# Cross-attention step of a decoder layer: which engine makes the row maxima, the variance sums and the q·w_q term

## What was changed

The product of q with w_q is no longer made by two matmuls against a tile of 128 equal columns of w_q. Pool multiplies the transposed context by w_q and adds the two halves (`weigh_q`, one batch per step), and one matmul against ones spreads the sum. The maxima with the constant (`smax`) and the two variance sums (`veps`) go from DVE to ACT. Pool starts `w_lo` only after DVE has made `shift`.

```diff
@@ cross_constants
+                    chain(pool.memset(cst["eps"][:], EPS))
...
-                    for k in range(KT):
-                        chain(pool.tensor_scalar(cst["wq_rows"][:, k, :], cst["ones"][:], cst["vec3"][:, 2, k:k + 1], None,
-                                                 ALU.mult))
@@ load_qT
-                    after(sp, scores_done, b - 2)
+                    after(sp, wq_q_done, b - 2)
@@ scores
-                    for k in range(KT):
-                        pe.matmul(s_ps, cst["wq_rows"][:, k, :], qT[t % 2][:, k, :].unsqueeze(1).broadcast_to([P, CT, NQ]),
-                                  start=(k == 0), stop=False)
+                    after(pe, wq_q_done, t)
+                    pe.matmul(s_ps, cst["ones"][:], q_sum[:].unsqueeze(1).broadcast_to([P, CT, NQ]), start=True, stop=False)
@@ block.scalar
                         act.activation(we_r[(t + 1) % 2][0][:], we32[:], ACT.Copy).then_inc(we_hi_done, 1)
+                    if live(t):
+                        act.wait_ge(z_mean_done, t + 1)
+                        after(act, z_rstd_done, t - 1)
+                        act.activation(veps[0][:], mv[0][:, :, 1], ACT.Identity, bias=cst["eps"][:]).then_inc(z_var_done, 1)
...
                         ins.then_inc(y2_done, 1)
+                    if live(t - 3):
+                        after(act, r3_mean_done, t - 3)
+                        after(act, r3_rstd_done, t - 4)
+                        act.activation(veps[1][:], mv[1 + (t - 3) % 2][:, :, 1], ACT.Identity, bias=cst["eps"][:])\
+                            .then_inc(r3_var_done, 1)
                     if live(t + 2):
                         after(act, neg_smax_done, t + 2)
                         after(act, turned_done, t + 1)
+                        act.activation(smax[:], neg_smax[:], ACT.Identity, scale=-1.0, bias=const[:]).then_inc(smax_done, 1)
@@ block.vector
-                    after(dve, neg_smax_done, t)
-                    after(dve, turned_done, t - 1)
-                    dve.tensor_scalar(smax[:], neg_smax[:], -1.0, const[:], ALU.mult, ALU.add).then_inc(smax_done, 1)
...
-                        dve.wait_ge(z_mean_done, t + 1)
-                        dve.tensor_scalar(veps[0][:], mv[0][:, :, 1], EPS, None, ALU.add).then_inc(z_var_done, 1)
...
-                        after(dve, r3_mean_done, b)
-                        after(dve, r3_rstd_done, b - 1)
-                        dve.tensor_scalar(veps[1][:], mv[n][:, :, 1], EPS, None, ALU.add).then_inc(r3_var_done, 1)
@@ block.gpsimd
+                def weigh_q(t):
+                    pool.wait_ge(qT_in[t % 2], 16 * (t // 2 + 1))
+                    after(pool, scores_done, t - 1)
+                    pool.tensor_tensor(q_scaled[:], qT[t % 2][:], vec3[:, 2, :].unsqueeze(2).broadcast_to([P, KT, NQ]),
+                                       ALU.mult).then_inc(q_scaled_done, 1)
+                    after(pool, q_scaled_done, t)
+                    pool.tensor_tensor(q_sum[:], q_scaled[:, 0, :], q_scaled[:, 1, :], ALU.add).then_inc(wq_q_done, 1)
+
+                weigh_q(0)
...
                         after(pool, w_hi_done, t + 1)
+                        if live(t):
+                            after(pool, z_shift_done, t)
                         pool.tensor_tensor(w_r[v_][1][:], w32[:], f(w_r[v_][0][:]), ALU.subtract).then_inc(w_lo_done, 1)
                         after(pool, we_hi_done, t + 1)
                         pool.tensor_tensor(we_r[v_][1][:], we32[:], f(we_r[v_][0][:]), ALU.subtract).then_inc(we_lo_done, 1)
+                    if live(t + 3):
+                        weigh_q(t + 3)
```

More of the change, by code:

```diff
@@ L98, in decoder_layer @@
         cst["const"] = sb("const", [P, 1])
-        cst["wq_rows"] = sb("wq_rows", [P, KT, P])
+        cst["eps"] = sb("eps", [P, 1])
         cst["ones"] = sb("ones", [P, P])
@@ L726, in cross_and_tree @@
         g_mat = sb("g_mat", [P, KT, NQ])
+        q_scaled = sb("q_scaled", [P, KT, NQ])
+        q_sum = sb("q_sum", [P, NQ])
         c_nat = [sb(f"c_nat{u}", [P, CT, D]) for u in range(2)]
@@ L785, in cross_and_tree @@
         z_done = [sem(f"z_done{ct}") for ct in range(CT)]
+        q_scaled_done, wq_q_done = sem("q_scaled_done"), sem("wq_q_done")
         z_stats_done, z_mean_done, z_var_done = sem("z_stats_done"), sem("z_mean_done"), sem("z_var_done")
```

## What the kernel has to compute

```python
# x: (32, 256, 256), ctx_1024: (32, 77, 256), all f32
x = layernorm(x + attention(x))                       # 16 heads, over the 32-long axis
# cross attention, c = x (256 x 256 for each of 32 b), q = ctx (77 x 256)
cq = einsum('bcd,bqd,d->bcq', c, q, w_cq) + b_cq
s  = (c @ w_c + b_c)[:, :, None] + (q @ w_q + b_q)[:, None, :] + cq
a  = softmax(s, axis=2);  c2q = a @ q
b_att = softmax(max(s, axis=2), axis=1);  q2c = b_att @ c
z  = concat([c, c2q, c * c2q, c * q2c]) @ W_l.T + b_l
x  = layernorm(x + z)
gate = sigmoid((x @ Wq.T) @ routers.T)                # 255 nodes of a tree, 8 levels
x  = layernorm(x + leaf_probs(gate) @ leaf_values @ Wout.T + Wout_b)
```

## The kernel as it stood

| | |
|---|---|
| median of 3 | 1319.13 us |
| the profiled execution | 1318.59 us, span 1316.8 us |
| PE busy, 1000 to 1100 us of the span | 100.00 us, granted clock 1.00 |
| DVE, ACT, Pool busy, same stretch | 92.81, 81.73, 80.80 us |
| Pool: mean of c_lo, we, we_lo, w_lo (128x512), from 1000 to 1200 us | 1.27, 1.29, 1.29, 1.28 us |
| Pool: mean of the two rstd (128x2) and of one y (128x256), same stretch | 0.71, 0.69, 1.34 us |
| DVE: mean of smax, veps of z, veps of r3 and shift (128x2), same stretch | 0.85, 0.38, 0.48, 0.15 us |
| step period, start of Pool's `we` to the next | 11.36 us |

### One profiled run, no edit

The page is one execution under the profiler, slowest core; times in us unless marked ns, Lnnn a source line. Parts: engine busy times, 40 slices in busy tenths (PEclk is TensorE's granted clock), DMA queues, the critical chain, the costliest instruction groups (busy, mean ns, idle before and its releaser), DMA issues. The chain is left out here.

```text
span 1316.8 us, 44420 instructions
## 1 busy us (share of the span) xinstructions
PE 1268.0 (96%) x19156; PEld 1119.3 (85%) x19156; DVE 938.0 (71%) x2159; ACT 578.3 (44%) x1180; POOL 433.8 (33%) x419
## 2 busy tenths in 40 slices
PE   7899999999999999999999999996799999999995
PEld 5788888888888888888888888885799999999995
DVE  3566666666666666666666666685499999999996
ACT  3333323323233222332223323221588888888882
POOL 0121212111021110211202102110368777777785
PEclk9999999999999999999999999998799999999998
DMA  5001111110110101101011010012111222212111
GB/s 183 18 20 42 36 49 35 26 35 18 43 34 24 37 18 43 34 22 40 18 42 35 19 42 18 26 43 59 31 33 57 63 64 64 64 64 64 64 37 45
DMA packets 57513, 56.16 MB, mean 43 GB/s; under 512 B 9283, under 2 KB 51686, under 8 KB 57318
## 3 DMA queue, kind: packets, MB, share of 16 engines
q1 hardware_dynamic: 57046, 52.80, 13.5%
q10 hardware_dynamic: 272, 0.52, 0.1%
HBM read 36.51 MB, written 16.78 MB: 40 GB/s over the span
## 5 line engine op out<-in xcount | busy, mean ns | idle before, releaser
L655 POOL TENSOR_TENSOR prob<-prob,rowinv 128x512 f32<-128x512 f32 x64 | 67.3, 1052 | 477.1 <-DVE rowinv L537 477.1
L283 PE MATMUL proj_ps<-xT_hi,w_hi 128*128 128x512 f32 x512 | 208.5, 407 | 11.0 <-DVE w_lo L572 9.7
L544 DVE STREAM_TRANSPOSE probT<-prob 32x512 f32<-32x512 f32 x256 | 180.0, 703 | 40.3 <-POOL prob L655 37.7
L283 PE MATMUL proj_ps<-xT_hi,w_lo 128*128 128x512 f32 x512 | 201.1, 393 | 0.0
L283 PE MATMUL proj_ps<-xT_lo,w_hi 128*128 128x512 f32 x512 | 200.3, 391 | 0.0
L347 PE MATMUL o_ps<-wo_hi,vecT_hi 128*128 128x256 f32 x512 | 143.3, 280 | 2.8 <-DVE vecT_lo L593 2.8
L347 PE MATMUL o_ps<-wo_hi,vecT_lo 128*128 128x256 f32 x512 | 143.1, 279 | 0.0
L347 PE MATMUL o_ps<-wo_lo,vecT_hi 128*128 128x256 f32 x512 | 142.8, 279 | 0.0
L444 ACT ACTIVATE prob<-prob 128x512 f32<-128x512 f32 x64 | 40.4, 632 | 222.5 <-DVE prob L528 222.5
L523 DVE TENSOR_REDUCE rowmax<-score_ps 128x16 f32<-128x512 f32 x64 | 44.3, 692 | 110.2 <-PE score_ps L316 110.1
L283 PEld LDWEIGHTS proj_ps<-xT_hi,w_hi 128*128 128x128 f32 x512 | 96.6, 189 | 30.5 <-issue 11.8
(11 more groups left out here) (161 smaller groups left out, 3337.6 us busy)
## 6 DMA issues: line engine op xcount, KB each, us to landing
x_cols<-in_xT_dram SPq DMA_DIRECT2D x16, 512.0 KB, 4.2
x_res<-in_x_rows_dram SPq DMA_DIRECT2D x64, 128.0 KB, 2.1
y_rows<-y_nat SPq DMA_DIRECT2D x256, 32.0 KB, 1.6
c_nat<-y_rows SPq DMA_DIRECT2D x32, 256.0 KB, 2.7
out_dram<-y SPq DMA_DIRECT2D x64, 128.0 KB, 1.8
cqT<-in_ctxT_dram SPq DMA_DIRECT2D x32, 77.0 KB, 2.4
q_nat<-in_ctx_dram SPq DMA_DIRECT2D x32, 77.0 KB
qT<-in_L_attn_Wkv_dram SPq DMA_DIRECT2D x2, 512.0 KB, 8.7
```

The lines of the kernel that those rows point to most:

```text
L283: ins = pe.matmul(dst[:], w[:, j, k, cols], t[:, k, :], start=(m == 0), stop=(m == 5))
L544: ins = dve.transpose(probT[b * L:(b + 1) * L, :, (b % 2) * L:(b % 2 + 1) * L], prob[b * L:(b + 1) * L, :, :])
L655: pool.tensor_tensor(prob[:], prob[:], rowinv[:].unsqueeze(2).broadcast_to([P, NH, L]), ALU.mult).then_inc(prob_done, 1)
```

## A guess before measuring

TensorE bounds the kernel at 11.36 us a step; halving w_q saves 0.265 us, but Pool's added 2.0 to 2.1 us leaves some 0.05 us. Over 31 steps that is 1.6 us: 1317.5 us, between 1311 and 1323.

## On the chip

The edit cost 1.6% of the run time.

The changed kernel took 1340.76 us (median of 6, 1339.83 to 1341.06) against 1319.0 us: a ratio of 1.0162, 95% interval 1.0149 to 1.0175. It is 21.8 us slower.

A forecast was written before the change was run, and what follows sets the result against it.

The forecast's parts named there:

- TensorE is the limit, and half of the w_q matmuls is worth 0.265 us a step: Cross stage: TensorE is busy throughout an 11.36 us step; halving the w_q matmuls gives at most 8.2 us in all.
- Pool takes on 2.0 to 2.1 us and itself sets a step of about 11.3 us: Cross stage: later `rstd` (0.8 to 0.9 us), `w_lo`'s wait (0.3) and `weigh_q` (0.92) fill Pool, leaving some 0.05 us saved.
- Pool's idle 2.11 us a step may be filled up: Cross stage, ahead of Pool's `we`: Pool may take on 1.85 us and still follow a step 0.265 us shorter.
- DVE, relieved of 1.7 us a step, is not the limit: Cross stage: DVE loses some 1.7 us of work a step and does not bound the step.
- The strongest way to the other side: ACT's small operations cost 0.45 us, Pool's additions reach 2.25 us, step 11.5 us, 1323 us; slower by over 0.2%: chance 0.28.

## Looking back

### Why the prediction was wrong

**The main cause.** The added work and waits move Pool's `c_lo` (a 128x512 subtraction) in the step until it runs when DVE scales q2 (the q2c vector), an operation on 128x2 elements that the change doesn't touch. DVE's tensor_scalar is then held until `c_lo` has ended, 1.36 us instead of 0.23, and Pool has to stand idle for 1.04 us after `c_lo`, since its next operation needs what ACT makes from q2 (`w4q`, 0.91 us, and two hand-overs). Pool's own cycle of 11.27 us becomes a step of 12.31 us. The changed kernel took 1340.76 us; with nothing but this operation moved to ACT it took 1313.87 us, and with it left on DVE but its input in PSUM 1314.91 us.

**TensorE is the limit, and half of the w_q matmuls is worth 0.265 us a step.** Right in size: from its start to the next group's, the w_q group went from 0.53 to 0.27 us. TensorE stopped being the limit, though.

**Pool takes on 2.0 to 2.1 us and itself sets a step of about 11.3 us.** Right as far as it went, and the terms too: `rstd` of z came 0.83 us later behind `we` (0.8 to 0.9 forecast), `w_lo` 0.37 us later behind that `rstd` (0.3), `weigh_q` took 0.80 us (0.92), and ACT's `veps` 0.28 us (0.25 to 0.35). With q2 moved to ACT the step measured 11.24 us. Two terms that the sum didn't have nearly cancel, which is luck: Pool's `rstd` of r3 took 0.88 us instead of 0.69 and its pair of `y` 2.44 us instead of 2.67, depending on which of them meets a DVE product of two SBUF tiles (last part).

**Pool's idle 2.11 us a step may be filled up.** This is the step that failed. I read the gap as spare time of Pool, to be taken from its end without a price until it is used up. It was also the time in which DVE's q2 ran undisturbed, 0.86 us after `c_lo` had ended. The gap ended with `w4q`, which follows q2; so once `c_lo` reaches q2, q2's end moves with `c_lo`'s, and 1.04 us of the gap can't be filled while q2 can be held. The usable part was 2.11 - 1.04 = 1.07 us, and the additions were about 2.0 us. The rows that warned of it were in the profile of the kernel before: smax, a DVE tensor_scalar of 128x2, took 0.85 us on average, and ended at 1061.91 with Pool's `we_lo` (1061.88), while q2, of the same shape, took 0.23 us in the gap.

```profile
1061.07 0.84 DVE L1099 TENSOR_SCALAR smax<-neg_smax,const 128x2 f32<-128x2 f32 x1
1060.59 1.29 POOL L1207 TENSOR_TENSOR we_lo<-we,we_hi 128x512 fp32r<-128x512 f32 x1
```

Both `veps`, of the same shape, ended within 0.03 us of Pool's `we` and `w_lo`, after 0.38 and 0.49 us. I took these times as work that DVE is relieved of, and not as a sign of what holds it.

**DVE, relieved of 1.7 us a step, is not the limit.** DVE was busy 81 us of 100 after, and still Pool's and TensorE's waits led to it: 1.1 us in one held operation is enough.

**The strongest way to the other side** was said to be ACT's small operations at 0.45 us each, for 1323 us. They took 0.28 to 0.29 us and were not the cause.

The Trainium skill's page "SBUF — State Buffer", section "Who interferes with whom", says that DVE and GpSimd (Pool) share one pair of SBUF ports, which goes to one of them for a whole instruction, and that DVE needs it for a tensor_scalar from SBUF to SBUF in a two-port mode, and for two SBUF inputs against a GpSimd instruction that reads SBUF. Which mode q2 ran in, no trace here shows. This case agrees with the page three times: q2 ended 0.02 us after `c_lo`; `shift`, which has two SBUF inputs, took 1.23 us beside `w_lo` and 0.16 us when `w_lo` was kept back; and q2 took 0.22 us beside `c_lo` with its tensor input in PSUM. It differs in one place: DVE's product of two SBUF tiles, `leaf`, took 0.42 us in the middle of Pool's `y`, which reads SBUF (rows in the last part), so not every such pair is held here.

Of the parts of the change: the w_q product on Pool alone left the time where it was (1317.62 us, interval of the ratio 0.9981 to 1.0): y2, z after its layer norm, came late for TensorE by some 0.23 us a step, which is most of the 0.265 us won. The change without the w_q part took 1321.28 us, with q2 at 0.48 us. The whole change without the wait that keeps `w_lo` back took 1343.31 us, since DVE's `shift` (128x2, of z's layer norm) was then held behind `w_lo`. That the sum is worse than its parts comes from where each of them puts Pool's operations against DVE's.

### What to carry to other kernels

- An engine's idle gap is only free as far as nobody else uses it. Before filling a gap on Pool, list the DVE operations that run in it and ask of each whether it may run beside a Pool operation; a 128x2 operation can then last as long as the Pool operation that it meets (here 1.36 us beside one of 1.30 us).
- Where a tiny DVE operation shows a long mean, compare its end with the ends on Pool's timeline. If they agree, its length isn't its work, and any change of Pool's schedule can pass the wait to another such operation, perhaps on the critical chain.
- Such a wait is lifted by taking the operation to ACT or its input to PSUM (here 26.9 and 25.8 us), with Pool's work left as it is.

### What the runs showed of the hardware

- The start that the records give doesn't say who goes first. q2's start is at 1059.41 and `c_lo`'s at 1059.45, and yet q2 ended with `c_lo`. Pool's `y` ran until 1059.48; whether q2 first waited behind `y` is not shown.
- A held operation isn't shown as a wait but as a long instruction: the profile lists no idle time of DVE for it, and the busy time of the engine includes it.
- Which Pool operation it meets matters. DVE's product `leaf` (128x256, both inputs in SBUF) ran in 0.42 us inside the first of Pool's two `y`. Beside `we_lo` the same product took 1.01 us, once, near the end of the run with q2 on ACT. Why `y` doesn't hold it stays open. The rows are from the changed kernel without the wait that keeps `w_lo` back:

```profile
1049.10 2.44 POOL L1232 TENSOR_SCALAR y<-r,mv,rstd 128x256 f32<-128x256 f32 x2
1049.63 0.42 DVE L1101 TENSOR_TENSOR leaf<-th,leaf 128x256 f32<-128x256 f32 x1
```

- The delay also goes the other way, though it is short. A Pool operation that starts while `leaf` runs on DVE takes 0.17 to 0.23 us longer: `rstd` 0.88 us instead of 0.69, or the pair of `y` 2.61 to 2.67 us instead of 2.44. Where `leaf` falls inside the first `y`, as above, both keep their shorter times. This is read from the seven traces; no run moved `leaf` to test it.
